# A graph attention kernel on one core: six one-hot tiles in place of three in the half stage, and VectorE's tile made four units ahead

**Trace summary.** How to read it: one execution, slowest core, us unless ns; L and a number is a source line. 1 busy time by engine, 2 the same in 40 slices (tenths; PEclk the granted TensorE clock), 3 DMA queues, 4 the chain that set the end, 5 groups by cost and what they waited for, 6 DMA issues and landing times. The chain is left out here.

```text
span 6213.7 us, 165181 instructions
## 1 busy us (share of the span) xinstructions
PE 4651.3 (75%) x32887; PEld 3045.2 (49%) x32888; DVE 4985.0 (80%) x27493; ACT 3942.9 (63%) x10423; POOL 3901.9 (63%) x5685
## 2 busy tenths in 40 slices
PE   1377777777777774788888888888557888885799
PEld 0144444444444443445455544444345555554799
DVE  6588888889998984799999999999877777777233
ACT  3366666667666664688888888888766666665000
POOL 2277777777777776566666655555368888886000
PEclk8599999999999997999999999999889999998899
DMA  8867777776666665655555555555357777774798
GB/s 216 241 219 232 230 227 235 222 234 223 214 226 223 217 217 183 190 156 154 157 156 157 157 155 154 155 153 154 98 153 212 212 214 211 213 210 138 306 362 339
DMA packets 913879, 1262.07 MB, mean 203 GB/s; under 512 B 268468, under 2 KB 775459, under 8 KB 894916
## 3 DMA queue, kind: packets, MB, share of 16 engines
q1 hardware_dynamic: 785592, 859.76, 49.6%
q0 software_dynamic: 88560, 318.29, 14.0%
q10 hardware_dynamic: 39580, 82.35, 3.7%
HBM read 833.17 MB, written 426.91 MB: 203 GB/s over the span
## 5 line engine op out<-in xcount | busy, mean ns | idle before, releaser
L889 POOL DMA_INDIRECT rows<-rowS,idx x1616 | 1649.2, 1021 | 544.1 <-issue 495.9
L1643 DVE CUSTOM_DVE_ANT_1 junk<-bufh,attb 128x128 bf16<-128x128 f32 x5472 | 1365.0, 295 | 0.0
L1604 POOL TENSOR_SCALAR one<-io128b,bufh 128x128 bf16<-128x128 bf16 x912 | 748.5, 821 | 807.3 <-DMA bufh<-rows 807.2
L962 DVE TENSOR_SCALAR one_c<-ioc,codes,pairS 128x392 bf16<-128x392 f16 x2352 | 909.7, 387 | 236.1 <-DMA pairS<-pairs 222.6
L2377 PE MATMUL psm<-msg,onem 128*128 128x260 f32 x3648 | 914.0, 395 | 239.6 <-issue 209.4
L1144 PE MATMUL psa<-one_c,one_s 128*128 128x392 bf16 x2352 | 550.8, 345 | 559.7 <-ACT cnts L1030 280.0
L2377 PEld LDWEIGHTS psm<-msg,onem 128*128 128x128 f32 x3648 | 644.0, 190 | 509.2 <-issue 437.8
L1726 PE MATMUL pre<-P3h,oneT 128*128 x5472 | 756.3, 274 | 0.0
L1682 ACT ACTIVATE lg<-pre 128x512 f32<-128x512 f32 x912 | 545.0, 598 | 305.3 <-PE pre L1726 280.2
L2343 DVE TENSOR_TENSOR msg<-oj,sums_lanes 128x512 f32<-128x512 f32 x608 | 541.0, 890 | 215.0 <-issue 195.2
L2313 ACT ACTIVATE dist_m<-io,sums_lanes 128x128 f32<-128x128 f32 x1216 | 455.0, 398 | 374.0 <-PE psm L2377 352.7
(11 more groups left out here) (300 smaller groups left out, 9274.6 us busy)
## 6 DMA issues: line engine op xcount, KB each, us to landing
bufh<-rows SPq DMA_DIRECT2D x912, 323.0 KB, 3.2
oj<-rows SPq DMA_DIRECT2D x912, 256.0 KB, 3.1
adj<-adj SPq DMA_DIRECT2D x70, 1568.0 KB, 9.6
adj<-cnts ACTq DMA_DIRECT2D x49, 1568.0 KB
eaS<-in_edge_attr_dram SPq DMA_DIRECT2D x201, 256.0 KB
low<-dlow SPq DMA_DIRECT2D x202, 252.0 KB
adj_early<-adj SPq DMA_DIRECT2D x28, 1568.0 KB, 8.8
rows<-blanktail POOLq DMA_DIRECT2D x20, 1615.0 KB, 44.1
```

What stands on the lines that cost most here:

```text
L889: eng.indirect_dma_start(out=m["rows"][h], out_offset=bass.IndirectOffsetOnAxis(ap=idx[s][:, k:k + 1], axis=0), in_=rows[s][:, k, :], in_o ...
L962: eng.tensor_scalar(one_c[r][:, k, :], m["ioc"][:, :], m["codes"][:, span(t * GQ + q, 1)], pair[q][:, k, 1:2], ALU.add, ALU.is_equal)
L1604: eng.tensor_scalar(one[j % PRE][:, 1, :], m["io128b"][:, :], buf[j][:, 1, 0, C + D:C + D + 1], 0.0, ALU.add, ALU.is_equal).then_inc(secon ...
L1643: ins = eng.tensor_tensor_reduce(junk[q][:, k * H + h, :, :], buf[j][:, k, :, h * D:(h + 1) * D], attb[:, :, h, :], 1.0, 0.0, ALU.mult, AL ...
```

**Starting point.**

| | before |
|---|---|
| measured, median of 3 runs | 6218.37 us (6209.33 to 6219.43) |
| profiled execution, its own time | 6215.42 us |
| span of its profile | 6213.7 us |
| VectorE busy in the span | 4985.0 us (80%) |
| TensorE busy in the span | 4651.3 us (75%) |
| ScalarE busy in the span | 3942.9 us (63%) |
| GpSimd busy in the span | 3901.9 us (63%) |
| half stage, first to last placing of VectorE | 2509.3 to 4446.7 us, 912 units |

**Computes.**

```python
edge_index = jnp.stack([src, dst])
i, j = (edge_index[0], edge_index[1])
x_i = x[i]
x_j = x[j]
out_i = act(jnp.concatenate([x_i, edge_attr], -1) @ W).reshape(-1, HEADS, DIM)   # act = softplus, HEADS 4, DIM 64
out_j = act(jnp.concatenate([x_j, edge_attr], -1) @ W).reshape(-1, HEADS, DIM)
alpha = act((jnp.concatenate([out_i, out_j], -1) * att).sum(-1))
...
alpha = segment_softmax(act(alpha), i, N_NODES)
aggr = jax.ops.segment_sum(out_j * alpha[:, :, None], i, num_segments=N_NODES)
```

**Change tried.** The half stage gets six one-hot tiles, one for each row buffer. GpSimd and VectorE wait, before they write the tile of unit j, until TensorE has turned what the same tile held six units before, in place of three. VectorE writes its half of the tile four units ahead of its sums in place of three. The number of row buffers, their loads, and `PRE` for the other tiles and PSUM stay as they are.

```diff
--- before.py
+++ after.py
@@ -1540,10 +1540,11 @@
 
     HB, NU = z.HB, z.NU
     n_it = NU // BU
+    AHEAD = 4
     with ExitStack() as ctx:
         P3 = sb(ctx, "P3h", [P, HB, PARTS, C], bf16)
         buf = [sb(ctx, f"bufh{j}", [P, UT, 2, RW], fp32) for j in range(BU)]
-        one = [sb(ctx, f"one{q}", [P, UT, P], bf16) for q in range(PRE)]
+        one = [sb(ctx, f"one{q}", [P, UT, P], bf16) for q in range(BU)]
         eaC = [sb(ctx, f"eaC{q}", [P, UT, D], fp32) for q in range(2)]
         eaT = [sb(ctx, f"eaTh{q}", [P, P], fp32) for q in range(2)]
         oneT = [sb(ctx, f"oneT{q}", [P, UT * P], bf16) for q in range(2)]
@@ -1597,11 +1598,10 @@
         def _(eng):
             def body(i, h):
                 for j in range(BU):
-                    o, c = before(i, j, PRE, BU)
                     eng.wait_ge(row_in[j], (i + 1) * 16)
-                    wait(eng, o_turned[o], c)
+                    wait(eng, o_turned[j], i)
                     eng.sem_inc(keeping, 1)
-                    eng.tensor_scalar(one[j % PRE][:, 1, :], m["io128b"][:, :], buf[j][:, 1, 0, C + D:C + D + 1], 0.0,
+                    eng.tensor_scalar(one[j][:, 1, :], m["io128b"][:, :], buf[j][:, 1, 0, C + D:C + D + 1], 0.0,
                                       ALU.add, ALU.is_equal).then_inc(second_ready[j], 1)
                     eng.tensor_copy(m["sums"][:, 0:1 + DOTS, span((i * BU + j) * UT, UT)],
                                     buf[j][:, :, 0, C + D:DOT + 1:2].rearrange("p k n -> p n k"))\
@@ -1617,11 +1617,9 @@
         def _(eng):
             def places(i, j):
 
-                q = j % PRE
-                o, c = before(i, j, PRE, BU)
                 eng.wait_ge(row_in[j], (i + 1) * 16)
-                wait(eng, o_turned[o], c)
-                eng.tensor_scalar(one[q][:, 0, :], m["io128b"][:, :], buf[j][:, 0, 0, C + D:C + D + 1], 0.0,
+                wait(eng, o_turned[j], i)
+                eng.tensor_scalar(one[j][:, 0, :], m["io128b"][:, :], buf[j][:, 0, 0, C + D:C + D + 1], 0.0,
                                   ALU.add, ALU.is_equal).then_inc(one_ready[j], 1)
 
             def finish(i, j):
@@ -1648,8 +1646,8 @@
 
             def body(i, h):
                 for j in range(BU):
-                    if not (last(i) and j + PRE >= BU):
-                        places(*seg(i, j + PRE, BU))
+                    if not (last(i) and j + AHEAD >= BU):
+                        places(*seg(i, j + AHEAD, BU))
                     finish(i, j)
                 eng.wait_ge(sp_read[BU - 1], i + 1)
                 w = BU * UT
@@ -1660,7 +1658,7 @@
                                   made[:, 0:DOTS, :], ALU.add).then_inc(kept, 1)
 
             eng.wait_ge(att_in, 32)
-            for j in range(PRE):
+            for j in range(AHEAD):
                 places(0, j)
             paired_parts(eng, z.its, body)
 
@@ -1707,7 +1705,7 @@
                 eng.wait_ge(second_ready[j], i + 1)
                 wait(eng, o_evac[o], c)
                 for k in range(UT):
-                    mm = eng.transpose(pso[q][:, k * P:(k + 1) * P], one[j % PRE][:, k, :], m["identb"][:, :])
+                    mm = eng.transpose(pso[q][:, k * P:(k + 1) * P], one[j][:, k, :], m["identb"][:, :])
                 mm.then_inc(o_turned[j], 1)
                 eng.wait_ge(ea_kept[j], i + 1)
                 eng.transpose(psx[q], eaC[q][:, :, :].rearrange("p k d -> p (k d)"), m["ident"][:, :]).then_inc(x_turned[j], 1)
```

**Predicted.** VectorE was taken to bound the half stage, waiting for rows once four ahead: 6218 us plus 912 x (2.70 - 2.13) = 520 us gives 6738 us, with old idle time inside the new waits. Predicted 6735 us, between 6610 and 6830.

**Effect.** Run time went up by 8.5%.

| | before | after |
|---|---|---|
| measured, median of 8 runs | 6214.05 us (6209.33 to 6219.43) | 6746.22 us (6741.1 to 6749.94) |
| span of the profile | 6213.7 us | 6749.0 us |
| VectorE busy in the span | 4985.0 us | 5034.0 us |
| half stage, first to last placing of VectorE | 2509.3 to 4446.7 us | 2511.8 to 4981.9 us |
| a unit (that, over 911) | 2.127 us | 2.711 us |

The change makes the kernel slower: the ratio of after to before is 1.0855, 95% interval 1.0843 to 1.0867, or 532 us. The stage grew by 2470.1 - 1937.4 = 533 us, so all of the loss lies in it.

A forecast was written before the change was run, and what follows sets the result against it.

The forecast's parts named there:

- VectorE sets the pace: Half stage: VectorE is the busiest engine, 373.92 us of 400 us, against TensorE's 345.39 us at the full granted clock.
- The row's round trip: VectorE's placing, four ahead: row wanted 1.9 us after being asked for, not 3.7; two units take 5.4 us, 2.70 a unit.
- Each second unit stands still for 1.6 us: VectorE's placing in the half stage: in-order VectorE waits 3.5 - 1.9 = 1.6 us for the row, every second unit.
- The time: Whole kernel: 912 x (2.70 - 2.13) = 520 us more than 6218 us, 6738 us; slower by over 0.2%: 93%.
- The old idle time: VectorE's queue, half stage: 31.5 us before the placing, 77.1 us before the first sum; about 100 us, inside the new waits.
- the strongest way to the other side: Row seen within about 2 us of its buffer coming free, old idle time gone: about 6130 us; faster by over 0.2%: 4%.

**Why the prediction was right, and where one step of it missed.**

The main cause: placing four units ahead makes VectorE, which works in order and sets this stage's pace, wait for a row whose buffer it has given back only one unit before. A row load takes 3.2 us from issue to landing; a unit's placing and sums take 1.9 us. In the changed kernel VectorE was idle 579.5 us for rows before its placing in 2440 us of the stage; before the change it was 0.5 us in 1920 us. With the placing three ahead again and all six tiles kept, the kernel took 6163.75 us against 6162.93 of the kernel before on the same chip, ratio 1.0003 (0.9993 to 1.0013). With the placing four ahead but fed from a constant column, so that it needed no row (which leaves out the choice of the right node for half the edges), it took 6158.51 us. With the placing four ahead but half a unit later in VectorE's order it took 6338.14 us, and with the placing five ahead 9077.79 us, one run each. The loss needs both the distance and the row; neither the tiles nor the distance by itself makes it.

- **VectorE sets the pace.** Right. It was busy 93% of the stage before; after, its waits for rows are the new idle time, and the stage grew by 533 us, which is the whole of the 532 us lost.
- **The row's round trip is 3.5 us, of which one unit of 1.9 us is hidden; two units then take 3.5 + 1.9 us.** Right in size: 2.70 us a unit was forecast and 2.711 measured. The same sum gave 2.30 us with the placing moved into the middle of the sums (measured 2.301) and 5.4 us with five ahead (measured 5.302). The last, as a round trip plus 1.9 us with nothing hidden, puts the round trip at 3.4 us under the lightest traffic.
- **Each second unit stands still for 1.6 us.** The spread came out otherwise. One wait of 1.61 us is in the trace, but VectorE waited at 642 of 898 placings, 0.9 us on average and at most 2.0. The sum over two units does not depend on how they share the wait, so the pace came out all the same.
- **The time.** 912 x 0.57 = 520 us more was forecast, 6738 us by the sum and 6735 given; 6746.22 measured. The difference of 532 us is 912 x 0.584.
- **The old idle time: about 100 us, to go at best, and otherwise inside the new waits.** The second half is right: in the changed kernel the wait for ScalarE was 0.4 us in 2440 us. The first half missed. It took the idle time of VectorE's queue before the placing for a wait until a tile was free, and the wait for ScalarE for a price of placing late. That idle time was 31.3 us in 1860 us with three tiles (on the chip of the result) and 26.8 us with six, three ahead and 69 times in both, so the tiles were hardly its cause. With four ahead and no row to wait for it was 21.7 us, 69 times again, and VectorE waited for ScalarE 54.4 us, against 55.1 us with three ahead. So the strongest way to the other side, 6130 us or 88 us under the 6218 us of before, was in fact worth 4 us (6158.51 against 6162.93, ratio 0.9987, 0.9977 to 0.9997). TensorE's wait for VectorE's tile, 345.8 us before its weight loads in 1860 us with three ahead, was gone in that run and the time stayed: it was not on the path.
- **TensorE's clock.** The prediction left it out, and nothing was lost by that: it fell to 0.95 in the stage, but VectorE's wait for the softplus was 0.4 us in 2440 us, so TensorE was not on the path. With the placing in the middle of the sums the clock stayed at 1.00 and 175 us were lost all the same.

The pace with nothing to wait for from memory is 2.11 us a unit and not the 1.9 us from one placing to the next where VectorE is undisturbed. With three ahead and six tiles VectorE was busy 1745.97 us of 1860 us, 1.98 us a unit, of which some 0.07 us are the two operations that keep the sums of six units. The other 0.13 us a unit are waits: in 1860 us, 55 us for ScalarE, 27 us before the placing for which the profile shows no cause, and 22 us for the last sums before they are copied. No kernel was run to take them away, and none had more than six row buffers, so what four ahead is worth with the row in time and the right node chosen is known only from the run with the constant column.

The Trainium skill, page "DMA: Bandwidth & Descriptors", section "Anatomy of one DMA — SWDGE (gpsimd) path", puts a transfer issued by GpSimd at about 2.0 us of nearly constant cost plus its bytes at 436 GB/s; for 323 KB this makes an estimate of 2.8 us. The traces are somewhat above it, with loads that SyncE's queue issues: medians of 3.2 us at 156 GB/s and at 122 GB/s, 3.1 us at 62 GB/s. So the traffic hardly mattered here; with one size of load, no run shows how much of the time is constant.

**What to carry to other kernels.**

Before an operation is moved k units ahead, count for its slowest input how many units lie between the release of its buffer and its use: with a ring of n buffers it is n - k - 1 units when the use comes just ahead of the unit's last work (6 - 3 - 1 = 2 here, 6 - 4 - 1 = 1 after). If that many units are shorter than the round trip, the engine that sets the pace stands still, and more tiles on the other side of the operation do not help. With r the round trip, w the work from the use of one unit to the release that follows it, and m the units of slack, the pace is the larger of the old one and (r + w) / (m + 1). With r = 3.5 us and w = 1.9 us this gives 2.70 us for four ahead (2.711 measured) and 5.4 us for five ahead (5.302); with the use moved into the middle of the sums w is 1.1 us, which gives 2.30 us (2.301). For three ahead it gives 1.8 us, and there the pace stayed at 2.11 us. All of this is one kernel with a ring of six.

**What the runs showed of the hardware.**

TensorE's granted clock went down together with a longer pace in kernels with the same work. It was 1.00 of 2.4 GHz at 2.11 and at 2.30 us a unit, 0.95 at 2.71 us a unit, and 0.51 (close to its lower level, 1.2 GHz) at 5.30 us a unit, where TensorE waited 1.8 us on average and at most 3.6 us for VectorE's tile before a turning. The Trainium skill, page "TensorE: Matmul & The Clock Gate", section "HAM oscillation — how this bites in real kernels", tells of a kernel in which a wait for data in each pass of a loop lets the clock fall again, at a cost in time. The traces agree that the clock falls with such waits: 0.95 with four ahead and 1.00 once the same kernel's placing needed no row. A cost in time is not seen in these runs: with four ahead VectorE waited 0.4 us in 2440 us for ScalarE, which takes up TensorE's products, and with five ahead not once in 3440 us; what it waited for was rows.
